# Six shared tiles behind the routed experts, the packed weights converted in nine parts, layer 1 begun in the tail

## The chip, the cores and the metric

The kernel runs on one core of a Trainium2 chip. The metric is the device time of one execution in microseconds (us), the median of several runs.

The engines are named as in the profile: PE (TensorE, matmuls; PEld its weight loads), DVE (VectorE), ACT (ScalarE), POOL (GpSimd), SP (SyncE, which here issues nearly all DMAs). Each works through its own queue in order; semaphores tie them together.

## What is computed

Two layers on x of shape (8, 512, 256), 4096 tokens of 256 numbers, each layer of the form x + attention(norm(x)) + ffn(norm(x)):

```python
xn = _layernorm(x)
x = x + attn0(xn) + ffn0(xn)     # softmax attention, 16 heads; 8 routed experts (top 2 of a softmax) + 1 shared
xn = _layernorm(x)
x = x + attn1(xn) + ffn1(xn)     # gated linear scan over each row of 512; sigmoid router, relu2 experts, shared relu2

# ffn0, one expert, inner width 352
h = silu((x @ w1 + b1) * (x @ w3 + b3));  y = h @ w2 + b2
# attn1: z = sigmoid(x Wz + bz), h~ = x Wh + bh, h[s] = (1-z) h[s-1] + z h~, result sigmoid(h Wg + bg) * h
# ffn1: router on sigmoid(x @ gate.T); latent = x @ fc1.T goes through the chosen experts; shared = relu2(x @ up.T) @ down.T
```

Every product is made as three float16 products (high x high, high x low, low x high), so each operand is split into a float16 high half and a float16 rest ("lo").

## The kernel before

Three phases, each a block of its own with one program per engine: `mix_phase` (layer 0's attention and router), `experts_phase` (layer 0's experts) and `layer1_phase`. Between two blocks every engine waits for the others.

**`experts_phase`** works in tiles of 256 tokens. `over_experts` gives every engine the same order: the head, shared tiles 0 to 10 (`HEAD_TILES` = 16 - `TAIL_TILES`; the last two of them have the stage `TURN`, with `table()` before them, which makes the list of tokens of each routed tile); then a loop over the eight routed experts, each with `new_expert(e)`, a first tile, `after_first(e)`, a loop over its other tiles and `last(e)`; then the tail, the other five shared tiles (stages 0 to 4), and `tail`. An expert has at least two tiles; there are 37 routed tiles here.

In a tile PE makes gate and up in three parts of the inner width (`gate_up`, banks 0 to 2), between them the transposes of the next routed tile's gathered rows (`x_transposes`, bank 3), and then the down products of the tile *before* (`out(i-1)`, banks 4 and 5). ACT adds the first bias (`bias1`, L1608), splits the next tile's transposed rows (`x_part`, L1599) and applies silu twice (`hidden`); DVE makes the product (`gated`, L1691), the low halves of the rows (`x_part`, L1684) and of h, and adds up the tile before into the one buffer `y` (`total_y`, L1707), for which the store before must have landed. SP stores it (`store`, L1467). The weights of an expert are loaded two experts ahead by `load_weights` (three DMAs, L1424 to L1426) and split in parts: `split_in` in the first tile and in `after_first` (L1588 on ACT, L1672 on DVE), `split_out` after the last.

SP's part of `new_expert(e)` loads the next biases (L1430, L1436) and, once the buffers are free, the weights of e+2. SP's part of a routed tile is its store, which waits for `y_ready`; that sum is made by DVE one tile later.

The weights of layer 1 lie packed in one array of 8208 columns (`PACK`). SP loads it in 12 parts of 684 columns (`load_pack`, L1473) in the head, and `pack_part` on ACT (L1623, high half) and DVE (L1754, low half) converts one part in each tile of the head from the second on and in the first two of the tail.

In the tail POOL gathers the routed rows of batch 0 of layer 1, DVE sums them (`first_sums`, stages 2 and 3) and makes the statistics, ACT normalises (`first_normalise`, L1647, stage 4, ahead of `hidden`), PE transposes (`front_transposes`, L1866, end of stage 4), and `tail` on ACT and DVE splits the result. **`layer1_phase`** then runs over the 8 batches; a `step` on PE begins with gate logits, `lat` (latent), `z0`, then `h0`, `z1`, `h1`, the eight `up` products, and so on. For batch b the step also prepares batch b+1: POOL gathers its routed rows (L2106), and DVE adds them in two `sums` (L2256).

Of the kernel before, what the change touches and what calls it, by code (L numbers as in the profile page):

```python
# [20 lines left out]
F16 = mybir.dt.float16  # L21
# [29 lines left out]
TAIL_TILES = 5  # L51
# [1213 lines left out]
class Front:  # L1265

    def __init__(self, nc, ctx, carried):
# [22 lines left out]
        self.tile_out = sb("y", [P, ETOK // P, D])  # L1290

# [10 lines left out]
        self.tile_stored = sig("y_stored", 16)  # L1302


def experts_phase(nc, w, dram, consts, route, packed, front, carried):
# [6 lines left out]
    with ExitStack() as ctx:  # L1312
# [105 lines left out]
        def _(sp):  # L1418
# [3 lines left out]
            def load_weights(e, u):  # L1422

                sp.dma_start(w13_32[:, u, :, :], row(w["w13"], e).rearrange("(c p) n -> p c n", p=P)).then_inc(e_loaded.sem, 16)  # L1424
                sp.dma_start(w2_32[:, u, 0:2, :], row(w["w2"], e)[0:2 * P, :].rearrange("(m p) n -> p m n", p=P)).then_inc(e_loaded.sem, 16)
                sp.dma_start(w2_32[0:HT[2][1], u, 2, :], row(w["w2"], e)[2 * P:H0, :]).then_inc(e_loaded.sem, 16)  # L1426
# [16 lines left out]
            def new_expert(e, u):  # L1443

                if is_int(e, 0):
                    return
                if is_int(e, E + 1):
                    return
                load_biases(e + 1, 1 - u)
                sp.wait_ge(e_loaded.sem, e_loaded.at(e))  # L1450
                sp.nop(nofuse=True)
                sp.wait_ge(e_hi.sem, e_hi.at(e - 1))
                sp.wait_ge(e_lo.sem, e_lo.at(e - 1))
                sp.nop(nofuse=True)
                load_weights(e + 2, u)
# [19 lines left out]
            def tile(i, u, before, stage, to_split=None):  # L1475
# [3 lines left out]
                if stage not in (HEAD, TURN):  # L1479
                    if stage == 1:  # L1480
                        load_turned(HEAD_TILES + 3, HEAD_TILES + 4, i)
                    store(i, dram["y"], HEAD_TILES + stage)
                    if stage + 2 < TAIL_TILES:
                        load_x1(stage + 2, HEAD_TILES + stage + 2)
# [14 lines left out]
                if is_int(i, HEAD_TILES - 1):  # L1499
                    load_pack(PACK_PARTS - 1)  # L1500

            def last(e, u, first):
                if is_int(e, 0):
                    store(HEAD_TILES - 1, dram["y"], HEAD_TILES - 1)
                    sp.wait_ge(carried.x1_stored.sem, carried.x1_stored.at(NB - 1))
                    for t in range(2):
                        load_x1(t, HEAD_TILES + t)
# [3 lines left out]
            def prologue():  # L1511
                sp.dma_start(turned[:, 2], turned_tile(dram["xnT"], 2)).then_inc(turned_loaded[2].sem, 16)
                load_biases(0, 0)
                for n in range(2):
                    load_x1(n, n)

# [66 lines left out]
        def _(act):  # L1583
# [41 lines left out]
            def tile(i, u, before, stage, to_split=None):  # L1625
# [25 lines left out]
            def tail(i, u):  # L1651
                for c in range(DC):
                    act.wait_ge(front.xT_psum.sem, front.xT_psum.at(0, c + 1))
                    act.activation(front.xT_hi[:, c, :], front_bank[c][:, :], ACT.Copy).then_inc(front.xT_hi_s.sem, 1)

# [3 lines left out]
            def after_first(e, u, first):  # L1659
                split_in(e + 1, 1 - u, 1, first)  # L1660

# [6 lines left out]
        def _(dve):  # L1668
# [41 lines left out]
            def total_shared(i, n, loads):  # L1710

                dve.wait_ge(x1_loaded[n % 2].sem, x1_loaded[n % 2].at(loads + n // 2))
                total_y(i, x1_rows[:, n % 2, :, :])

            def total_before(i, before, stage):
                if stage in (HEAD, TURN):
                    total_shared(i - 1, i - 1, 0)
                elif stage in range(1, TAIL_TILES):
                    total_shared(i - 1, stage - 1, (HEAD_TILES - 1) // 2)
# [3 lines left out]
            def tile(i, u, before, stage, to_split=None):  # L1723
# [15 lines left out]
                if stage in (HEAD, TURN) and not is_int(i, 0):  # L1739
                    pack_part(i - 1)  # L1740
                elif stage in range(2):
                    pack_part(HEAD_TILES - 1 + stage)
                elif stage == TAIL_TILES - 3:
                    first_sums(0)
                    first_sums(1)
                elif stage == TAIL_TILES - 2:
                    first_sums(2)
                    first_sums(3)
                    first_statistics()

# [35 lines left out]
            def tail(i, u):  # L1786
# [4 lines left out]
                total_shared(i, TAIL_TILES - 1, (HEAD_TILES - 1) // 2)  # L1791
                first_slots(1)
# [4 lines left out]
            def after_first(e, u, first):  # L1797
                split_in(e + 1, 1 - u, 1, first)

# [12 lines left out]
        def _(pe):  # L1812
# [83 lines left out]
            over_experts(pe, lambda: None, new_expert, tile, after_first, lambda e, u, first: None, table, out)  # L1896
# [9 lines left out]
PACK_PARTS = HEAD_TILES + 1  # L1906
# [6 lines left out]
def layer1_phase(nc, w, dram, consts, route, packed, front, carried, out):  # L1913
# [3 lines left out]
    with ExitStack() as ctx:  # L1917
# [15 lines left out]
        bias = sb("l1_bias", [P, 3 * DC])  # L1933
        neg_bz = sb("neg_bz", [P, DC])
        corr = sb("corr", [P, E])
# [12 lines left out]
        lat_hi, lat_lo = (sb(f"lat_{k}", [P, S], F16) for k in ("hi", "lo"))  # L1948

        sc = sb("l1_sc", [P, TT, E])  # L1950
# [32 lines left out]
        loaded = sig("l1_loaded", 16 * 3)  # L1983
        neg_bz_s = sig("neg_bz_s", 1)
        lg_psum = sig("l1_lg_psum", 1)
        lat_psum = sig("lat_psum", 1)
        z_psum = sig("z_psum", DC)
        h_psum = sig("h_psum", DC)
        sc_s = sig("sc_s", 1)
        zs_s = sig("zs_s", DC)  # L1990
        keep_s = sig("keep_s", DC)
        lat_hi_s = sig("lat_hi_s", 1)
# [71 lines left out]
        def _(sp):  # L2064
            sp.dma_start(bias[:, :], w["bias"]).then_inc(loaded.sem, 16)
            sp.dma_start(corr[:, :], w["corr"].partition_broadcast(P)).then_inc(loaded.sem, 16)
            sp.dma_start(neg_bz[:, :], w["bias"][:, BZ:BZ + DC]).then_inc(loaded.sem, 16)

# [68 lines left out]
        def _(act):  # L2137
            act.wait_ge(loaded.sem, loaded.at(0))
            act.wait_ge(neg_bz_s.sem, 1)
# [40 lines left out]
            def step(b, u, before, more):  # L2180
                act.wait_ge(lg_psum.sem, lg_psum.at(b))
                act.activation(sc[:, :, :], ring("gate")[:, 0:TT * E].rearrange("p (t e) -> p t e", e=E),
                               ACT.Sigmoid).then_inc(sc_s.sem, 1)
                act.wait_ge(lat_psum.sem, lat_psum.at(b))
                act.activation(lat_hi[:, :], ring("lat")[:, :], ACT.Copy).then_inc(lat_hi_s.sem, 1)
# [48 lines left out]
        def _(dve):  # L2234
            dve.wait_ge(loaded.sem, loaded.at(0))
            dve.tensor_scalar(neg_bz[:, :], neg_bz[:, :], -1.0, None, ALU.mult).then_inc(neg_bz_s.sem, 1)

# [129 lines left out]
            def step(b, u, before, more):  # L2367
# [9 lines left out]
                if more:  # L2377
# [5 lines left out]
                if more:  # L2383
                    sums(b + 1, 1 - u, 1)
# [3 lines left out]
                up_square(b, 5)  # L2388
                for n in range(2):
# [28 lines left out]
        def _(pe):  # L2418
# [69 lines left out]
            def step(b, u, before, more):  # L2488
                pe.wait_ge(xT_lo_s.sem, xT_lo_s.at(b))
                if before:  # L2490
                    pe.wait_ge(he_sq_s.sem, he_sq_s.at(b - 1))
                for t in range(TT):
                    tok = slice(t * P, (t + 1) * P)
                    mm = three_products(pe, ring("gate")[:, t * E:(t + 1) * E], lambda c: xT_hi[:, c, tok], lambda c: xT_lo[:, c, tok],
                                        lambda c: part(w_hi, "gate", c, slice(0, E)), lambda c: part(w_lo, "gate", c, slice(0, E)),
                                        range(DC))
                mm.then_inc(lg_psum.sem, 1)
                from_x(ring("lat")[:, :], "fc1", slice(0, LAT)).then_inc(lat_psum.sem, 1)
                from_x(ring("z0")[:, :], "wz", slice(0, P)).then_inc(z_psum.sem, 1)
# [137 lines left out]
```

## Time and profile before

| | us |
|---|---|
| median of 3 runs (lowest, highest) | 1198.26 (1196.45, 1200.08) |
| profiled execution, its own time | 1196.1 |
| its span, first to last instruction | 1194.3 |
| PE busy | 1114.1 (93%) |
| DVE busy | 895.0 (75%) |
| ACT busy | 675.7 (57%) |
| POOL busy | 530.7 (44%) |

The span is that of the profiled execution; its own time has what lies around it, 1.8 us, besides. All times below are us from the start of the span. The experts phase lies at about 453 to 817, its routed experts at about 530 to 780, and layer 1 from 817 on. Idle time of an engine stands in square brackets with what ended it.

### The profile page before, as it was taken

Reading aid. Unit: us, or ns where it says so; the run is one execution under the profiler, and the core shown is the slowest. Engines: PE = TensorE matmul, PEld = TensorE weight load, DVE = VectorE, ACT = ScalarE, POOL = GpSimd, SP = SyncE. Lnnn points to the kernel's source line nnn. Section 1 sums busy time; section 2 is a strip of 40 time slices with the busy share of each in tenths; the row PEclk is TensorE's granted clock in tenths of the full one; section 3 lists DMA queues with packets and bytes.
Section 4 is the critical chain, followed back from the end, with each engine's and each line's share of the span. In section 5 each row is a group of like instructions: output and inputs, shape, how many; then the busy total and the mean of one; then the engine's idle time right before and its main releaser. Section 6 shows DMA issues by size and latency. Waiting matters only on the chain. (4 is left out here: it accounts for less than half of the span.)

```text
span 1194.3 us, 26768 instructions
## 1 busy us (share of the span) xinstructions
PE 1114.1 (93%) x8899; PEld 748.3 (63%) x8931; DVE 895.0 (75%) x2220; ACT 675.7 (57%) x1464; POOL 530.7 (44%) x743
## 2 busy tenths in 40 slices
PE   6799999999899888998999999997999999999998
PEld 3345545555555547888999888983655646646555
DVE  5878898888888766975666666775787876877876
ACT  2355565565565564665656666655564654664653
POOL 6442433434343238654444434332746646547415
PEclk9699999999999999999999999997999999999999
DMA  6448435445333406655422553442241341331211
GB/s 163 108 90 229 99 64 115 98 95 104 69 81 82 98 19 189 218 166 165 124 82 86 152 133 124 123 154 80 89 134 36 108 141 35 106 111 61 93 47 61
DMA packets 105044, 129.36 MB, mean 108 GB/s; under 512 B 14976, under 2 KB 92736, under 8 KB 103936
## 3 DMA queue, kind: packets, MB, share of 16 engines
q1 hardware_dynamic: 93712, 109.08, 34.5%
q0 software_dynamic: 6912, 18.88, 5.5%
q10 hardware_dynamic: 4336, 0.34, 0.3%
q8 instruction: 46, 0.75, 0.3%
q14 instruction: 38, 0.31, 0.1%
HBM read 84.70 MB, written 43.38 MB: 107 GB/s over the span
## 5 line engine op out<-in xcount | busy, mean ns | idle before, releaser
L594 ACT ACTIVATE p<-bank 128x384 f32<-128x384 f32 (+1 forms) x384 | 191.7, 531 | 185.0 <-PE bank L1070 134.9
L826 DVE TENSOR_REDUCE neg_max<-bank 128x1 f16<-128x384 f32 (+3 forms) x352 | 219.7, 640 | 64.2 <-PE bank L1058 56.6
L511 POOL TENSOR_SCALAR_AFFINE_SELECT p<-p 128x256 f32<-128x256 f32 x256 | 104.6, 412 | 233.8 <-ACT p L594 233.2
L1055 PE MATMUL bank<-k_stack,q_stack 96*128 96x384 f16 (+3 forms) x512 | 133.2, 312 | 21.4 <-DVE neg_max L826 13.4
L1531 POOL DMA_INDIRECT fetched<-xn_dram,token_now x80 | 81.3, 1016 | 42.9 <-POOL token_now L1527 30.7
L2121 POOL TENSOR_TENSOR up_lo<-up_sq,up_hi 128x512 f16<-128x512 f32 x32 | 43.9, 1399 | 120.7 <-ACT up_hi L2178 120.7
L2132 POOL TENSOR_TENSOR he_lo<-he_sq,he_hi 128x512 f16<-128x512 f32 x64 | 79.8, 1269 | 36.7 <-ACT he_hi L2221 36.6
L1070 PE MATMUL bank<-q_stack,k_stack 97*128 97x512 f16 (+1 forms) x256 | 91.5, 360 | 2.7 <-ACT p L594 1.0
L1608 ACT ACTIVATE wqkv<-bank,b 128x256 f32<-128x256 f32 (+1 forms) x126 | 58.6, 468 | 51.8 <-PE bank L183 48.4
L1697 DVE TENSOR_TENSOR h_lo<-h,h_hi 128x256 f16<-128x256 f32 x159 | 67.7, 429 | 22.7 <-ACT h_hi L1617 21.8
L1091 PE MATMUL bank<-p,v_aug 128*32 128x512 f32 (+3 forms) x1024 | 83.8, 446 | 0.5 <-POOL p L511 0.5
L1055 PEld LDWEIGHTS bank<-k_stack,q_stack 96*128 96x128 f16 x512 | 45.2, 99 | 59.6 <-DVE neg_max L826 41.9
L181 PE MATMUL bank<-xT,pack_hi 128*128 128x512 f16 x208 | 79.9, 384 | 2.5 <-DVE up_sq L2335 2.5
L182 PE MATMUL bank<-xT,pack_hi 128*128 128x512 f16 x208 | 79.8, 384 | 0.0
L183 PE MATMUL bank<-xT,pack_lo 128*128 128x512 f16 x208 | 79.8, 384 | 0.0
L1615 ACT ACTIVATE h<-wqkv 128x256 f32<-128x256 f32 x159 | 64.9, 408 | 21.8 <-DVE wqkv L1691 16.9
L1058 PE MATMUL bank<-mask_qk,identb 128*128 128x128 bf16 (+1 forms) x321 | 76.7, 239 | 0.0
L1691 DVE SCALAR_TENSOR_TENSOR wqkv<-bank,b,wqkv 128x256 f32<-128x256 f32 (+1 forms) x126 | 58.6, 478 | 23.8 <-ACT wqkv L1608 19.3
L182 PE MATMUL bank<-pack_lo,up_hi 128*128 128x256 f16 x256 | 69.8, 273 | 0.0
L181 PE MATMUL bank<-pack_hi,up_hi 128*128 128x256 f16 x256 | 69.8, 273 | 0.0
L183 PE MATMUL bank<-pack_hi,up_lo 128*128 128x256 f16 x256 | 69.8, 273 | 0.0
L2106 POOL DMA_INDIRECT rows_k<-y_routed_dram,slot x56 | 56.5, 1008 | 27.7 <-issue 15.9
(348 smaller groups left out, 3379.7 us busy)
## 6 DMA issues: line engine op xcount, KB each, us to landing
w_bc<-wT_dram SPq DMA_DIRECT2D x8, 2048.0 KB, 8.3
y_routed_dram<-y SPq DMA_DIRECT2D x37, 256.0 KB
w<-in_w SPq DMA_DIRECT2D x10, 704.0 KB
pack<-in_pack SPq DMA_DIRECT2D x12, 342.0 KB, 4.2
xr<-in_x SPq DMA_DIRECT2D x8, 512.0 KB, 6.7
xn_dram<-xn SPq DMA_DIRECT2D x8, 512.0 KB, 3.0
qk_hi_dram<-qk_hi SPq DMA_DIRECT2D x16, 256.0 KB, 2.7
qk_lo_dram<-qk_lo SPq DMA_DIRECT2D x16, 256.0 KB, 3.0
```

The source lines that it names most:

```text
L181: pe.matmul(out, hi_a(c), hi_b(c), start=first and x == 0, stop=False)
L182: pe.matmul(out, hi_a(c), lo_b(c), start=False, stop=False)
L183: mm = pe.matmul(out, lo_a(c), hi_b(c), start=False, stop=last and x == n - 1)
L511: pool.affine_select(out=diagonal, in_=diagonal, pattern=[[0, 2], [1, P]], compare_op=ALU.is_ge, fill=0.0, base=0, channel_multiplier=-1). ...
L594: act.activation(p32[:, s // GH % 2, s % GH, cols], s_bank[n][:, 0:cols.stop - cols.start], ACT.Exp).then_inc(p_exp.sem, 1)
L826: dve.tensor_reduce(neg_max[:, g % 2, 0:GH * TT].rearrange("p (h t) -> p h t", t=TT)[:, heads[0]:heads[-1] + 1, j], a_bank[c % 2][:, 0:len ...
L1055: pe.matmul(to[:, at * w:(at + 1) * w], q_stack[0:STK, u, h0 + h, j * P:(j + 1) * P], k_stack[0:STK, u, h0 + h, 0:w], start=at == 0, stop= ...
L1058: pe.matmul(diagonal, identb[:, :], mask_qk[:, 0:len(heads), :], start=False, stop=True).then_inc(a_psum.sem, 1)
L1070: mm = pe.matmul(to[:, 0:S - n * P], k_stack[0:AUG, u, h, n * P:(n + 1) * P], q_stack[0:AUG, u, h, n * P:S], start=True, stop=True)
L1091: mm = pe.matmul(out_of(g)[VW * h:VW * (h + 1), k * P:S], v_aug[:, b % 2, k, GH * (g % NG) + h, :], p32[:, g % 2, h, P_OFF[k]:P_OFF[k] + S ...
L1531: pool.indirect_dma_start(fetched[:, u, half, :], None, dram["xn"], bass.IndirectOffsetOnAxis(token_now[:, u, half:half + 1], 0)).then_inc ...
L2132: pool.tensor_tensor(he_lo[:, e, :], he_sq[:, e % EB, :], he_hi[:, e, :], ALU.subtract).then_inc(he_lo_s.sem, 1)
```

## The change

`TAIL_TILES` goes from 5 to 6, so the head has ten shared tiles and the tail six. The packed weights come in nine parts of 912 columns: part e is loaded by SP at the start of `new_expert(e)` (part 0 in head tile 7) and converted in `after_first(e)`. Expert 1's and 2's weights are loaded in two steps, gate and up in tiles 2 and 5, down in tiles 3 and 6, and behind the store of the tile before. In the tail the sums stay at stages 2 and 3, normalising goes to stage 4 of six, behind `hidden`, the transposes to the end of stage 5, and `first_slots(1)` (the slots of batch 1) to stage 4; PE then makes the gate logits, `lat` and `z0` of batch 0 in its `tail` of the experts phase, and ACT the sigmoid of the logits and the latent's high half. Layer 1's step 0 starts with `h0`. In step 0 DVE's two `sums` for batch 1 move to later places. Three small loads of layer 1 (`bias`, `corr`, `neg_bz`) move to SP's prologue of the experts phase.

```diff
-TAIL_TILES = 5
+TAIL_TILES = 6
-PACK_PARTS = HEAD_TILES + 1
+PACK_PARTS = E + 1
@@ experts_phase, SP
             def new_expert(e, u):
+                load_pack(e)
                 load_biases(e + 1, 1 - u)
                 sp.wait_ge(e_loaded.sem, e_loaded.at(e))
...
             def tile(i, u, before, stage, to_split=None):
                 if stage == ROUTED:
                     store(i, dram["y_routed"], i - HEAD_TILES)
                     return
...
-                load_pack(i)
                 load_turned(i + 3, i + 3 + (i + 3) // HEAD_TILES, i)
-                if is_int(i, 1):
-                    sp.wait_ge(b_loaded.sem, b_loaded.at(0))
-                    load_biases(1, 1)
-                    load_weights(1, 1)
-                if is_int(i, 5):
-                    sp.wait_ge(e_loaded.sem, e_loaded.at(0))
-                    load_weights(2, 0)
                 if before is not None:
                     store(i - 1, dram["y"], i - 1)
                     if i + 1 < HEAD_TILES - 1:
                         load_x1(i + 1, i + 1)
-                if is_int(i, HEAD_TILES - 1):
-                    load_pack(PACK_PARTS - 1)
+                if is_int(i, 2):
+                    sp.wait_ge(b_loaded.sem, b_loaded.at(0))
+                    load_biases(1, 1)
+                    load_gate_up(1, 1)
+                if is_int(i, 3):
+                    load_down(1, 1)
+                if is_int(i, 5):
+                    sp.wait_ge(e_loaded.sem, e_loaded.at(0))
+                    load_gate_up(2, 0)
+                if is_int(i, 6):
+                    load_down(2, 0)
+                if is_int(i, 7):
+                    load_pack(0)
@@ experts_phase, ACT: tile
-                if stage == TAIL_TILES - 1:
-                    first_normalise()
                 for m in range(HM):
                     hidden(i, m)
-                if stage in (HEAD, TURN) and not is_int(i, 0):
-                    pack_part(i - 1)
-                elif stage in range(2):
-                    pack_part(HEAD_TILES - 1 + stage)
+                if stage == TAIL_TILES - 2:
+                    first_normalise()
+                if stage == TAIL_TILES - 1:
+                    first_x_high()
@@ ACT and DVE
             def after_first(e, u, first):
                 split_in(e + 1, 1 - u, 1, first)
+                pack_part(e)
@@ DVE: tile
+                elif stage == TAIL_TILES - 2:
+                    dve.wait_ge(front.loaded.sem, front.loaded.at(0))
+                    dve.tensor_scalar(front.neg_bz[:, :], front.neg_bz[:, :], -1.0, None, ALU.mult).then_inc(front.neg_bz_s.sem, 1)
+                    first_slots(1)
+                elif stage == TAIL_TILES - 1:
+                    first_x_low()
@@ PE
+            def tail(i, u):
+                out(i, u)
+                first_products(i)
+
+            def first_products(i):
+                pe.wait_ge(front.xT_lo_s.sem, front.xT_lo_s.at(0))
+                pe.wait_ge(prod_s.sem, prod_s.at(i))
...
+                mm.then_inc(front.lg_psum.sem, 1)
+                from_x(bank[1][:, :], "fc1", LAT).then_inc(front.lat_psum.sem, 1)
+                from_x(bank[2][:, :], "wz", P).then_inc(front.z_psum.sem, 1)
@@ layer1_phase, DVE: step
-                if more:
+                if more and before:
                     sums(b + 1, 1 - u, 0)
                 up_square(b, 1)
                 scan(b, 0)
                 up_square(b, 3)
                 scan(b, 1)
                 if more:
-                    sums(b + 1, 1 - u, 1)
+                    sums(b + 1, 1 - u, 1 if before else 0)
                 for c in range(DC):
                     dve.wait_ge(hT_hi_s.sem, hT_hi_s.at(b, c + 1))
                     dve.tensor_tensor(hT_lo[:, c, :], hT[:, c, :], hT_hi[:, c, :], ALU.subtract).then_inc(hT_lo_s.sem, 1)
                 up_square(b, 5)
+                if more and not before:
+                    sums(b + 1, 1 - u, 1)
```

The head's `pack_part` calls go from DVE's `tile` as from ACT's, and in `layer1_phase` the first three products and their two ACT steps are skipped for batch 0.

## Rows read from the trace of the kernel before

**Rows 1.** By stage: us; busy PE, PEld, DVE, ACT, POOL; PEclk; DMA; GB/s.
```profile
542.00:772.00 230.00, 220.82 (x2006) 201.20 (x2004) 149.59 (x339) 143.37 (x371) 96.00 (x137) 1.00 0.42 122
...
804.00:823.00 19.00, 11.25 (x66) 5.98 (x65) 6.49 (x24) 6.89 (x16) 5.64 (x9) 0.64 0.24 74
```
**Rows 2.** Timeline of ACT, second expert, behind its first tile (start, us, instruction).
```profile
582.89 0.78 ACT L1588 ACTIVATE w_hi<-w 128x704 f16<-128x704 f32 x1
```
**Rows 3.** Timeline of SP, bias loads of experts 1, 2, 3, 8.
```profile
541.53 0.38 SPq L1430 DMA_DIRECT2D b<-in_b  x1
...
586.38 0.38 SPq L1430 DMA_DIRECT2D b<-in_b  x1
...
657.40 0.38 SPq L1430 DMA_DIRECT2D b<-in_b  x1
...
771.60 0.38 SPq L1430 DMA_DIRECT2D b<-in_b  x1
```
**Rows 4.** Timeline of PE, third tile counted from those experts' first.
```profile
540.66 0.28 PE L181 MATMUL bank<-gT_hi,w_hi 128*128 128x256 f16 x1
...
588.31 0.28 PE L181 MATMUL bank<-gT_hi,shared_in 128*128 128x256 f16 x1
...
658.64 0.27 PE L181 MATMUL bank<-gT_hi,w_hi 128*128 128x256 f16 x1
...
773.54 0.27 PE L181 MATMUL bank<-gT_hi,w_hi 128*128 128x256 f16 x1
```
**Rows 5.** Instructions on the tile pack (durations in ns, first and last start).
```profile
L1623 ACT ACTIVATE pack_hi<-pack x12: 756/757/760, 462.2 to 787.3; 128x684 f16<-128x684 f32 x12
L1754 DVE TENSOR_TENSOR pack_lo<-pack,pack_hi x12: 852/856/864, 465.6 to 788.4; 128x684 f16<-128x684 f32 x12
...
DMA to landing us min/median/max: 3.5/4.2/7.4
```
**Rows 6.** Timeline of DVE, second expert, tile behind the first.
```profile
584.83 1.05 DVE L1691 SCALAR_TENSOR_TENSOR wqkv<-bank,b,wqkv 128x256 f32<-128x256 f32 x2
587.17 0.69 DVE L1684 TENSOR_TENSOR gT_lo<-bank,gT_hi 128x512 f16<-128x512 f32 x1 [1.29 <-ACT gT_hi L1599]
```
**Rows 7.** Timeline of PE, its two waits behind a store.
```profile
475.62 0.40 PE L181 MATMUL bank<-shared_out,h_hi 128*128 128x256 f16 x1 [4.52 <-DVE y L1707]
...
554.55 0.28 PE L181 MATMUL bank<-w_hi,h_hi 128*128 128x256 f16 x1 [3.03 <-DVE y L1707]
```
**Rows 8.** Busy time and clock around those two waits.
```profile
474.00:476.00 2.00, 0.38 (x2) 0.28 (x3) 1.19 (x5) 0.00 (x0) 2.00 (x4) 0.65 0.27 104
...
480.00:482.00 2.00, 2.00 (x14) 1.51 (x13) 1.84 (x6) 1.24 (x4) 2.00 (x4) 0.65 0.25 94
...
554.00:556.00 2.00, 1.45 (x14) 1.30 (x15) 2.00 (x6) 0.58 (x2) 0.33 (x1) 1.00 0.44 138
```
**Rows 9.** Timeline of SP, the first store of the head.
```profile
467.07 0.93 SPq L1467 DMA_DIRECT2D y_dram<-y  x1
```
**Rows 10.** Timeline of PE at the seam: last tile, block change, first products.
```profile
802.01 0.27 PE L181 MATMUL bank<-w_hi,h_hi 128*128 128x256 f16 x1
...
808.16 1.12 PE L1866 MATMUL bank<-identf,l_xn 128*128 128x128 f32 x8 [4.01 <-ACT l_xn L1647]
811.20 0.39 PE L181 MATMUL bank<-w_hi,h_hi 128*128 128x256 f16 x1 [1.92 <-DVE y L1707]
...
817.02 0.17 PE L181 MATMUL bank<-pack_hi,xT 128*128 128x8 f16 x1 [1.81 <-PEq L1312]
...
817.66 0.59 PE L181 MATMUL bank<-xT,pack_hi 128*128 128x512 f16 x1
...
822.74 0.39 PE L181 MATMUL bank<-xT,pack_hi 128*128 128x512 f16 x1
```
**Rows 11.** Timeline of ACT, normalising batch 0.
```profile
806.03 2.07 ACT L1647 ACTIVATE l_xn<-x,shift,l_rstd 128x256 f32<-128x256 f32 x4 [3.35 <-POOL shift L1580]
```
**Rows 12.** Timeline of DVE, layer 1, first sum of batch 1.
```profile
829.39 1.67 DVE L2256 SCALAR_TENSOR_TENSOR x<-rows_k,wk,xr 128x256 f32<-128x256 f32 x4 [1.06 <-DMA rows_k<-y_routed_dram,slot]
```

More of the change, by code:

```diff
@@ L1738, in tile @@
                     place(i)
[L1739 to L1743, printed above, removed]
+                if stage == TAIL_TILES - 4:
                     first_sums(0)
                     first_sums(1)
-                elif stage == TAIL_TILES - 2:
+                elif stage == TAIL_TILES - 3:
                     first_sums(2)
@@ L1798, in after_first @@
                 split_in(e + 1, 1 - u, 1, first)
+                pack_part(e)
             def last(e, u, first):
@@ L1894, in after_first, with tail, from_x @@
                     pe.nop(nofuse=True)
-            over_experts(pe, lambda: None, new_expert, tile, after_first, lambda e, u, first: None, table, out)
+            def tail(i, u):
+                out(i, u)
[3 more added lines that the diff above has]
+                pe.wait_ge(prod_s.sem, prod_s.at(i))
+                def from_x(to, name, n):
+                    at, (_, width) = PACK[name]
+                    return three_products(pe, to, lambda c: pack_hi[:, at + c * width:at + c * width + n],
+                                          lambda c: pack_lo[:, at + c * width:at + c * width + n],
+                                          lambda c: front.xT_hi[:, c, :], lambda c: front.xT_lo[:, c, :], range(DC))
+                at = PACK["gate"][0]
+                for t in range(TT):
+                    tok = slice(t * P, (t + 1) * P)
+                    mm = three_products(pe, bank[0][:, t * E:(t + 1) * E], lambda c: front.xT_hi[:, c, tok],
+                                        lambda c: front.xT_lo[:, c, tok], lambda c: pack_hi[:, at + c * E:at + (c + 1) * E],
+                                        lambda c: pack_lo[:, at + c * E:at + (c + 1) * E], range(DC))
+                mm.then_inc(front.lg_psum.sem, 1)
+                from_x(bank[1][:, :], "fc1", LAT).then_inc(front.lat_psum.sem, 1)
+                from_x(bank[2][:, :], "wz", P).then_inc(front.z_psum.sem, 1)
+            over_experts(pe, lambda: None, new_expert, tile, after_first, lambda e, u, first: None, table, tail)
 PACK = {}
@@ L2180, in step @@
             def step(b, u, before, more):
[L2181 to L2185, printed above, removed]
+                if before:
+                    act.wait_ge(lg_psum.sem, lg_psum.at(b))
+                    act.activation(sc[:, :, :], ring("gate")[:, 0:TT * E].rearrange("p (t e) -> p t e", e=E),
+                                   ACT.Sigmoid).then_inc(sc_s.sem, 1)
+                    act.wait_ge(lat_psum.sem, lat_psum.at(b))
+                    act.activation(lat_hi[:, :], ring("lat")[:, :], ACT.Copy).then_inc(lat_hi_s.sem, 1)
                 for c in range(DC):
@@ L2488, in step @@
             def step(b, u, before, more):
-                pe.wait_ge(xT_lo_s.sem, xT_lo_s.at(b))
                 if before:
+                    pe.wait_ge(xT_lo_s.sem, xT_lo_s.at(b))
                     pe.wait_ge(he_sq_s.sem, he_sq_s.at(b - 1))
[L2492 to L2499, printed above, removed]
+                    for t in range(TT):
+                        tok = slice(t * P, (t + 1) * P)
+                        mm = three_products(pe, ring("gate")[:, t * E:(t + 1) * E], lambda c: xT_hi[:, c, tok], lambda c: xT_lo[:, c, tok],
+                                            lambda c: part(w_hi, "gate", c, slice(0, E)), lambda c: part(w_lo, "gate", c, slice(0, E)),
+                                            range(DC))
+                    mm.then_inc(lg_psum.sem, 1)
+                    from_x(ring("lat")[:, :], "fc1", slice(0, LAT)).then_inc(lat_psum.sem, 1)
+                    from_x(ring("z0")[:, :], "wz", slice(0, P)).then_inc(z_psum.sem, 1)
                 pe.wait_ge(sc_s.sem, sc_s.at(b))
```

71 lines of the change are left out of this document (40 added, 31 removed).

## The prediction

> **What bounds the kernel now.** I read the views in this order: busy time by stage, TensorE's waits stage by stage, then the timelines of ScalarE, SyncE (SP), TensorE and VectorE at the places that the change touches. In the routed stage TensorE is busy 220.8 of 230 us at the full clock; the seam to layer 1 is different, 11.3 of 19 us at a mean clock of 0.64 [rows 1]. So a wait put into the routed stage is paid in full, as TensorE has next to no idle time to give back, while work taken out of the seam's chain is gained. The routed stage runs by tiles: TensorE does gate and up of tile i, the transposes of tile i+1, then the down products of tile i-1, and begins tile i+1 only when ScalarE and VectorE have made that tile's transposed rows, which in their queues stand behind everything of tile i.
>
> **The pack parts at the experts.** After the first tile of expert e, ScalarE goes through `after_first`: the second weight split, then, new, `pack_part(e)`, which waits for the DMA of part e. VectorE waits behind it for the high half. At the second expert's first tile the split starts at 582.89 and takes 0.78 [rows 2]: ScalarE stands at the new wait at 583.7. The load that it waits for is issued in `new_expert(e)` on SP, and SP comes there only after storing the previous expert's last tile, whose sum VectorE makes during this same first tile. Before the change that place is the bias load: 586.38 for the second expert [rows 3]. The load is thus *issued* 2.7 us after its consumer begins to wait.
>
> Then: 4.2 us to landing, the median of the twelve 342 KB loads (3.5 to 7.4) [rows 5]. A part is now 912 columns, 456 KB. Bounds: 3.5, the fastest row, and 5.6, the median times 912/684. The queue is calmer here than in the stage where those loads ran, so I stay with 4.2. After it 0.1 to wake, the high half 0.76 x 4/3 = 1.0, the low half on VectorE 0.86 x 4/3 = 1.1 [rows 5], then what VectorE still owes before the third tile can start: two gated products, 1.05, and the low half of the transposed rows, 0.69 [rows 6]. In all 8.2 us from SP's issue to TensorE's restart.
>
> The Trainium skill's page "DMA: Bandwidth & Descriptors" (Anatomy of one DMA) fits a transfer at 2.0 us plus its bytes at 436 GB/s, there for loads issued by GpSimd; for 456 KB that gives an estimate of 3.1 us, and the sum below would be 9 us smaller by it. The same page (Rules for kernel authors) says to issue a DMA early and wait on it late, and this edit does the reverse.
>
> TensorE meanwhile works on: the second tile's gate and up products and the first tile's down products need nothing from behind the wait. It reaches the third tile at 588.31, 1.9 us after the issue [rows 4, 3], and loses 8.2 - 1.9 = 6.3 us. So at the second, fourth, sixth and eighth expert (the last: issue 771.60, next tile 773.54). At the third, fifth and seventh the issue comes later, at 657.40 against 658.64, and the loss is 8.2 - 1.2 = 7.0. At the first expert SP has stored and reloaded more beforehand: issue 541.53, third tile 540.66, loss 8.2 + 0.9 = 9.1. Sum: 4 x 6.3 + 3 x 7.0 + 9.1 = 55.3 us. One idle of before disappears inside the first of these: TensorE's 3.03 us behind a store at 554.55 [rows 7], since that store's weights land while everybody waits. Leaves **+52.3**.
>
> **The clock.** Such idles are 6 us and more. The trace has one of 4.5 us, ending at 475.62 [rows 7]: the granted clock was 1.00, full, before it and half (1.2 GHz) when work resumed, until some 1.4 us into the stretch from 480, so 5.8 us of work ran at half speed and 2.9 were lost. After the 3.03 us idle that ended at 554.55 the clock stayed 1.00 [rows 8]. Bounds for eight stalls: 0, and 8 x 4.6 = 37 from the seam, where half speed holds from the out products at 811.20 (18 matmuls, 3.8 us) to 822.74 [rows 10], about 9.2 us of work. The stalls are longer than the one that paid 2.9, so I go near 8 x 2.9 = 23 but not all the way, as the fall need not come each time: **+18**.
>
> **The head.** Before, SP issues expert 1's weights (704, 256 and 96 KB) in tile 1 ahead of the first store, which goes out at 467.07 behind them [rows 9]; VectorE may not overwrite `y` until it landed, and TensorE idles the 4.52 us to 475.62 [rows 7] and loses the 2.9 to the clock. After the change the store goes first, gate and up follow in tile 2, down in tile 3. Each then has a tile of some 6 us ahead of the next store's need: **-7.4**. The pack parts taken out of the head tiles free ScalarE and VectorE there, at a place where TensorE is busy without a gap; worth nothing, as the biases are made in time already. Part 0, loaded in tile 7 for tile 8, has the table's matmuls and a tile to land: nothing. Three more small loads in the prologue replace the first pack load in SP's queue: nothing. One tile moved from head to tail costs the same in either place.
>
> **The tail.** Before: the last tile's gate and up products end at 802.0 (the next row is the out product at 802.01), and `h0` of layer 1 starts at 822.74: 20.7 us [rows 10]. In it lie 4.01 us of waiting for the normalised rows, 1.92 for VectorE's sum, 1.81 at the change of blocks, and half-speed work. After: statistics and normalising stand one tile earlier, so the transposes find their rows. ScalarE's normalising (2.07 us [rows 11]) now ends as the last tile's products end, so the last biases, hidden parts and the sum that frees the output banks come 4.4 us later. From the last gate product: down products of the tile before 2.1 and transposes 1.1, wait to 4.4 for that sum, last down products 2.0, gate logits 0.64 (24 matmuls, 817.02 to 817.66 [rows 10]), two products of six at 0.22 each 2.6, block change 1.0. That is 10.7: a gain of 10.0. The sigmoid's table load, 1.3 us in layer 1's start before, now runs under the products.
>
> In layer 1 the gather of batch 1 still starts after the block change; VectorE waited 1.06 us for it, to 829.39 [rows 12]. Its sums now stand after the second scan, which I put 13 us after `h0`, so the 1.06 goes; but the router's first results come only after the block change and `z1` waits some 0.7 longer for the latent's low half, and the second sum now stands just ahead of the up products' low halves, which TensorE needs 3 us later. Together +0.3: **-9.7** for the tail.
>
> **The sum.** +52.3 + 18 - 7.4 - 9.7 = +53.2. The profiled execution spans 1194.3 and took 1196.1, so 1249.3; its own time lies 2.2 us (0.2%) under the median of the runs. I predict **1249**, as the profile has the terms.
>
> **Rivals.**
> 1. *The stalls come, the clock holds.* For it: the 3.03 us idle without a fall. Against: the 4.5 us one. 1249 - 18 = 1231. Chance 0.20.
> 2. *The load hides and the kernel gets faster.* Only head and tail then count: 1196.1 - 17.1 = 1179. It decides where a boundary costs under 17.1/8 = 2.1 us, that is if SP issued the load 4.2 us earlier than the bias load stands now, before 582.2. For it: ScalarE idles in every tile. Against: SP is held by a store whose sum is only made in that tile. 0.06.
> 3. *The head gains nothing.* The 704 KB load of tile 2 delays the store of tile 2 as the whole 1056 KB did that of tile 0. 1249 + 7.4 = 1256. 0.10, as the next store comes a tile later.
> 4. *Slower loads.* 5.6 us to landing: 8 x 1.4 = 11 more, and the clock's full 23: 1265. 0.12.
>
> My forecast has 0.50; 0.02 is left for no change. About 0.3% is what a measurement of this kernel can tell from none. Slower 0.92, same 0.02, faster 0.06. The range runs from the fastest landings without a fall of the clock, 1249 - 5.6 - 18 = 1225 less 3 for what existing idles take up, 1222, to slow landings with most of the clock's bound, 1275; it leaves out rival 2 and the worst clock.
>
> **What would show it.** Right: eight waits of ScalarE for the pack's DMA, 7 us each and 10 at the first; TensorE idle 6 to 9 us ahead of each expert's third tile (of the next expert's first, where it has two); half clock behind them; no idle of 4 us in the head; the transposes and the first `lat` and `z0` products ahead of the block change without waits over 2 us. Wrong: pack loads issued before ScalarE's split, or TensorE busy as before in the routed stage. The forecast fails if SP's order of events at an expert is not the one I read.

## The result and the profile after

The changed kernel takes 1247.46 us in the median (1245.87 to 1249.51), the kernel before 1198.59: the ratio is 1.041, 95% interval 1.040 to 1.042. The profiled execution of the changed kernel took 1244.8 us with a span of 1243.1, 48.8 more than before.

Begin with what the engines wait for in the stretch from the mix phase to layer 1 (engine, line, what it waits for: us in total, times, longest).

```profile
ACT pack_hi L1650 <- DMA pack<-in_pack: 58.7, 8, 10.6
DVE pack_lo L1789 <- ACT pack_hi L1650: 58.7, 8, 10.5
...
PE bank L181 <- DVE gT_lo L1717: 51.4, 8, 9.7
```

Eight waits of ScalarE for the packed weights, and under them eight of TensorE, one at each expert. One of them, at the second expert, in order of time. ScalarE and SP around it (start, us, instruction, idle before and its releaser):

```profile
581.70 0.78 ACT L1615 ACTIVATE w_hi<-w 128x704 f16<-128x704 f32 x1
589.00 0.96 ACT L1650 ACTIVATE pack_hi<-pack  x1 [6.53 <-DMA pack<-in_pack]
```

```profile
585.26 0.38 SPq L1494 DMA_DIRECT2D pack<-in_pack  x1
585.83 0.37 SPq L1450 DMA_DIRECT2D b<-in_b  x1
```

ScalarE stands at the wait from 582.5. SP issues the load at 585.26, 2.8 us later, in the place where the bias load stood [rows 3]. It lands 3.7 us on, and TensorE goes on at 593.18. The same moment on TensorE, with the third expert's, and then the instructions on the tile `pack` (durations in ns):

```profile
587.00 0.27 PE L183 MATMUL bank<-shared_out,h_lo 96*128 96x256 f16 x1
593.18 0.39 PE L181 MATMUL bank<-gT_hi,shared_in 128*128 128x256 f16 x1 [5.90 <-DVE gT_lo L1717]
...
671.39 0.39 PE L181 MATMUL bank<-gT_hi,w_hi 128*128 128x256 f16 x1 [6.33 <-DVE gT_lo L1717]
```

```profile
L1494 SPq DMA_DIRECT2D pack<-in_pack x9: 383/384/501, 498.9 to 812.4; - x9
L1650 ACT ACTIVATE pack_hi<-pack x9: 948/962/963, 512.9 to 816.1; - x8, 128x912 f16<-128x912 f32 x1
L1789 DVE TENSOR_TENSOR pack_lo<-pack,pack_hi x9: 1096/1108/1110, 514.3 to 817.4; - x8, 128x912 f16<-128x912 f32 x1
...
DMA to landing us min/median/max: 3.6/3.7/4.8
```

The routed stage, a stretch of the same 230 us as in [rows 1], and a microsecond behind the first stall (us; busy PE, PEld, DVE, ACT, POOL; clock; DMA; GB/s):

```profile
542.00:772.00 230.00, 198.72 (x1713) 176.90 (x1712) 130.39 (x292) 125.58 (x320) 81.45 (x117) 0.92 0.35 107
543.00:544.00 1.00, 1.00 (x7) 0.69 (x5) 0.08 (x1) 0.47 (x1) 0.00 (x0) 0.50 0.13 46
```

TensorE was busy 220.8 us of such a stretch at a clock of 1.00; now it is busy 198.7 at 0.92, and behind the stall the granted clock is the lower level, 1.2 GHz. From 540.53 the matmuls are 0.21 us apart until 544.77, and 0.11 from there on. Over the eight stalls some 30.7 us of work ran like that; at full clock it takes half the time, so 15.4 us were lost.

The other places: the table in the head and the end (both TensorE), then VectorE's last placements in the head and its two sums in layer 1's first step, and POOL's work beside the second of these.

```profile
499.91 5.06 PE L1923 MATMUL bank<-in_column,in_lane 128*128 128x116 f16 x64 [3.99 <-issue]
```

```profile
856.02 0.27 PE L181 MATMUL bank<-w_hi,h_hi 128*128 128x256 f16 x1
...
857.99 1.04 PE L1903 MATMUL bank<-identf,l_xn 128*128 128x128 f32 x8
...
860.23 0.28 PE L181 MATMUL bank<-w_hi,h_hi 128*128 128x256 f16 x1 [1.20 <-DVE y L1740]
```

```profile
497.86 1.83 DVE L1794 TENSOR_SCALAR in_column<-bv_row,xT 128x116 f16<-128x116 f16 x8
...
878.92 1.65 DVE L2302 SCALAR_TENSOR_TENSOR x<-rows_k,wk,xr 128x256 f32<-128x256 f32 x4
...
882.28 3.47 DVE L2302 SCALAR_TENSOR_TENSOR x<-rows_k,wk,x 128x256 f32<-128x256 f32 x4
```

```profile
882.83 3.93 POOL L2170 TENSOR_TENSOR up_lo<-up_sq,up_hi 128x512 f16<-128x512 f32 x3 [6.11 <-ACT up_hi L2226]
```

At the end the transposes have no wait where before they had 4.01, and from the last gate and up product (856.0) to `h0` (865.90) it is 9.9 us instead of 20.7 [rows 10]. But the table waits 3.99 us and runs mostly at the lower clock (0.57 from 500 to 504), which it did not before, and layer 1's second sums take twice as long as its first. "issue" as the end of that wait means that the profile names no releaser. TensorE there waits for the last square behind them (waits from the tail's last products to the end of layer 1's first step):

```profile
PE bank L181 <- DVE up_sq L2381: 4.1, 2, 3.3
```

The span by stretches, between rows that both timelines have; the shared tile that moved from the head to the end (54 matmuls at 0.109 us, 5.9 us) is taken out of both:

| stretch | before | after | difference | predicted |
|---|---|---|---|---|
| start of the shared tiles (run variation) | 453.8 | 452.5 | -1.3 | 0 |
| shared tiles to the table's end | 60.5 | 52.6 | -7.9, less the tile: -2.0 | -7.4 |
| to the last gate and up products (stalls, clock, lost idles) | 287.8 | 350.9 | +63.2, less the tile: +57.3 | +70.3 |
| to `h0` | 20.7 | 9.9 | -10.8 | -10.0 |
| layer 1, first step to its combined experts | 41.0 | 46.3 | +5.3 | +0.3 |
| the rest of layer 1 | 330.6 | 330.9 | +0.3 | 0 |
| sum | | | +48.8 | +53.2 |

### The profile page after: what moved, and what is told of

Its sections match the earlier page's. It is cut to its first block and busy times, and to the rows that moved or that the text cites. A ratio compares the mean times of both kernels' runs of the same rounds, so it can differ in the third digit from the quotient of the medians.

```text
span 1243.1 us, 26827 instructions
## 1 busy us (share of the span) xinstructions
PE 1122.6 (90%) x8899; PEld 754.6 (61%) x8931; DVE 898.3 (72%) x2217; ACT 676.2 (54%) x1461; POOL 524.3 (42%) x743
## 5 line engine op out<-in xcount | busy, mean ns | idle before, releaser
L181 PE MATMUL bank<-gT_hi,w_hi 128*128 128x256 f16 (+1 forms) x228 | 66.7, 293 | 35.5 <-DVE gT_lo L1717 34.0
L1558 POOL DMA_INDIRECT fetched<-xn_dram,token_now x80 | 80.0, 1000 | 42.9 <-POOL token_now L1554 30.7
L1635 ACT ACTIVATE wqkv<-bank,b 128x256 f32<-128x256 f32 x129 | 59.4, 468 | 59.3 <-PE bank L183 59.0
L1724 DVE SCALAR_TENSOR_TENSOR wqkv<-bank,b,wqkv 128x256 f32<-128x256 f32 x129 | 59.9, 478 | 42.5 <-ACT wqkv L1635 42.5
L1566 POOL COPY xg<-fetched 128x512 f32<-128x512 f32 x38 | 24.2, 636 | 138.1 <-PE bank L1854 76.0
L181 PE MATMUL bank<-gT_hi,shared_in 128*128 128x256 f16 (+1 forms) x228 | 64.9, 284 | 17.4 <-DVE gT_lo L1717 17.4
```

The lines of the kernel that those rows point to most:

```text
L181: pe.matmul(out, hi_a(c), hi_b(c), start=first and x == 0, stop=False)
L1558: pool.indirect_dma_start(fetched[:, u, half, :], None, dram["xn"], bass.IndirectOffsetOnAxis(token_now[:, u, half:half + 1], 0)).then_inc ...
```

## The experiments

The theory to be tested: eight loads, issued behind a store that waits for the tile in work, cost 51.4 us of waiting and 15.4 of clock, less some 9 of small idles that vanish under them. All kernels but pack_alone are edits of the changed kernel. Rivals: the conversion costs wherever it stands; the loads' traffic costs wherever it is hidden; the clock costs nothing beside the waiting. Each ratio is against the kernel before in the same series (medians 1197.7, 1198.5 and 1196.6).

| kernel | us | ratio | 95% interval |
|---|---|---|---|
| early_load | 1199.5 | 1.0018 | 0.9998 to 1.0038 |
| late_convert | 1201.2 | 1.0030 | 1.0013 to 1.0047 |
| busy_pe | 1232.3 | 1.0292 | 1.0271 to 1.0314 |
| pack_alone | 1248.1 | 1.0428 | 1.0408 to 1.0447 |
| head_load | 1193.1 | 0.9951 | 0.9937 to 0.9965 |
| later_load | 1190.7 | 0.9925 | 0.9912 to 0.9939 |
| rest_alone | 1195.4 | 0.9978 | 0.9964 to 0.9992 |
| later_all | 1183.2 | 0.9863 | 0.9848 to 0.9878 |
| act_queue | 1191.9 | 0.9951 | 0.9933 to 0.9969 |
| later_places | 1183.2 | 0.9895 | 0.9879 to 0.9910 |
| later_sums | 1186.8 | 0.9921 | 0.9908 to 0.9935 |

**Loads one expert earlier (early_load).**

```
 def new_expert(e, u):
-    load_pack(e)
+    load_pack(e + 1)
 ...
-if is_int(i, 7):
-    load_pack(0)
+if i in (7, 8):
+    load_pack(i - 7)
```

> The changed kernel, but each of the nine loads of the packed weights is issued one expert earlier: part 0 at head tile 7, part 1 at head tile 8, part e+1 when expert e begins (the last expert loads a part of padding). Everything else, the conversions at the experts too, stands as in the changed kernel. Theory of the waits: ScalarE finds every part in place, its eight waits of 6.5 to 10.6 us (58.7 in the sum of waits) vanish, TensorE's eight stalls (51.4 us above the gaps of before) and the half clock behind them (about 15) go with them, and the small idles of the routed tiles, about 8 us, come back: 1247.5 - 58.7 = 1189 us, 1184 to 1196. Rival, the conversion itself and the bigger parts' traffic beside the experts are what costs: nothing vanishes but a little of the waiting, and it stays above 1230. Rival, the waits cost but the clock does not come back: about 1204.

Measured 1199.5 us: ScalarE waits for no part and the stalls are gone, 48 us below the changed kernel, so the wait and not the conversion was the bulk. But it is 10 us more than expected. From the first to the last transposes of the routed tiles it is 257.7 us, against 246.7 before and 296.6 in the changed kernel. TensorE's waits there, and one of VectorE's at the seventh expert:

```profile
PE bank L181 <- DVE y L1740: 7.8, 4, 3.7
PE bank L181 <- DVE gT_lo L1717: 4.4, 4, 1.8
```

```profile
757.44 0.76 DVE L1740 TENSOR_TENSOR y<-bank,b 128x256 f32<-128x256 f32 x2 [4.57 <-DMA y_routed_dram<-y]
```

VectorE's sum of a tile waits for the tile before to be stored, and that store stands behind the packed part, the biases and the weights. TensorE's waits are only 3.9 us more than before (14.3 against 10.4 from 513 to 771). The larger part of the 11 us is the clock: behind three of these waits, of 3.67, 1.77 and 2.32 us, the matmuls are 0.21 us apart for 13.0 us in all, which is 6.5 us lost. Before, the routed stage had the full clock, 1.00 [rows 1]; here the mean of the stretch is 0.97.

**Conversions at the end of the expert (late_convert).** `pack_part(e)` moves from `after_first` to `last` on ScalarE and VectorE; the loads stay.

> The changed kernel with the loads where they are (issued when the expert begins), but each part is converted after the last tile of its expert, behind the split of the down weights, instead of behind the first tile. Theory of the waits: by then the part has long landed, so no wait: 1189 us, and up to 9 more if the 0.96 us of ScalarE and 1.1 us of VectorE delay the first tile of the next expert (8 times about 1): 1187 to 1198. Rival, conversion work or traffic costs wherever it stands: above 1230.

1201.2 us. ScalarE's waits for the parts sum to 0.2 us: the stalls can be taken away from the reader's side too. Missed from above again, and the routed stretch is again 257.6. Here the low half of the transposed rows is what TensorE waits for most, 8.5 us in seven waits: the conversion now stands ahead of the next expert's first tile. But the load stands in front of the store here too, and this run does not part the two.

**Filled stalls (busy_pe).**

```
 def after_first(e, u, first):
     if not is_int(e, 0):
         pe.wait_ge(e_lo.sem, e_lo.at(e - 1))
         pe.nop(nofuse=True)
+        for _ in range(20):
+            pe.matmul(bank[6][:, :], w13_hi[u][:, 0, 0:P],
+                      w13_hi[u][:, 0, 0:512], start=True, stop=True)
```

> The changed kernel with all its waits, plus 20 matmuls 128x512 whose result nobody reads, on TensorE behind the first tile of each of the eight experts: about 4.3 us of work at full clock in place of part of the stall of 5.6 to 9.7 us. Theory: of the stall's price about 15 us in sum is the half clock behind it; TensorE idles then 1.3 to 2 us at seven experts and about 5 at the first, the clock stays up behind most of them, and the time falls by 11 to 15 us: 1232 to 1237. Rival, the clock behind the stalls costs nothing beside the waiting, since ScalarE and VectorE set the pace there: 1247. Rival, the added work lies on the path: up to 1247 + 8 x 4.3 = 1282.

1232.3 us, 15.2 less than the changed kernel (14.0 by the ratios) for 20 x 8 matmuls more. ScalarE still waits 58.0 us for the parts. Two of TensorE's waits, the first and second expert's, and the stage:

```profile
541.73 0.39 PE L181 MATMUL bank<-gT_hi,w_hi 128*128 128x256 f16 x1 [5.79 <-DVE gT_lo L1717]
...
594.08 0.28 PE L181 MATMUL bank<-gT_hi,shared_in 128*128 128x256 f16 x1 [1.55 <-DVE gT_lo L1717]
```

```profile
542.00:768.00 226.00, 216.66 (x1848) 185.88 (x1847) 134.86 (x302) 129.93 (x332) 84.28 (x120) 0.99 0.39 111
```

Behind 1.55 us of idle the first matmul takes 0.28, full speed; behind 5.79 still 0.39. From the end of the first stall to the last gate and up products it is 301.9 us instead of 315.4: the 13.5 us that come back are the 15.4 lost in the changed kernel less the 1.9 that the first stall still costs. So the clock has a price of its own beside the waiting, and the rivals by which it holds or costs nothing both fall.

**The packed weights alone (pack_alone).** The kernel before with nine parts instead of twelve, loaded in `new_expert(e)`, converted in `after_first`; nothing else of the change.

> The kernel before, with one part of the change alone: nine parts of the packed weights instead of twelve, loaded when an expert begins and converted behind its first tile (part 0 at head tile 7), and no part at the head or the end. Tail, head order and layer 1 stand as before. Theory of the waits: this part alone costs 51.4 + 15.4 - 8.1 = 58.7, less what the head's lighter ScalarE and VectorE give (0 to 3): 1198.6 + 57 = 1256, 1250 to 1260, above the changed kernel, whose other parts give back about 10. Rival, the other parts of the change (six tiles at the end, layer 1's first products and sums) hold a share of the loss: below 1247.

1248.1 us: +50, not +57, though TensorE's eight waits sum to 50.6. Most of the difference comes back in the head: shared tiles to the table's end take 53.6 us, 6.9 less than before, without the new order of loads. Of the wait of 4.52 us for a sum of `y` [rows 7] this is left:

```profile
472.47 0.28 PE L181 MATMUL bank<-shared_out,h_hi 128*128 128x256 f16 x1 [1.05 <-DVE y L1704]
```

The weights still stand ahead of the first store here. Taking the packed parts out of the head is enough to end the idle; whether their transfers or their conversions made it is not shown.

**All loads in the head (head_load), and loads behind the first store (later_load).**

```
 def new_expert(e, u):
-    load_pack(e)
 ...
-if is_int(i, 7):
-    load_pack(0)
+if i in range(PACK_PARTS):        # head_load
+    load_pack(i)
```

```
 def new_expert(e, u):
-    load_pack(e)
 ...
-over_experts(sp, ..., lambda e, u, first: None, last, ...)
+over_experts(sp, ..., lambda e, u, first: load_pack(e + 1), last, ...)   # later_load
```

> The changed kernel with its conversions at the experts, but with all nine parts of the packed weights loaded in head tiles 0 to 8, one each, none at the experts. With the loads one expert earlier (1199.5 us, ratio 1.002) the stalls went, but the routed tiles took 257.7 us from the first to the last of their transposes, where before has 246.7. Theory of the traffic: the 456 KB stand in front of the first tile's store of y, VectorE's sum waits for that store and TensorE for the sum; without loads at the experts the stretch is back at 247 to 250, and the time is 1188 to 1194 if the head takes the loads for nothing, up to 1201 if the head's wait of before (7.4 us with its clock) comes back. Rival, the conversion itself (0.95 and 1.1 us) delays the routed tiles: the stretch stays at 255 to 258.

> The changed kernel, but part e+1 is loaded behind the store of expert e's first tile (part 1 behind the tile that turns to the experts), an expert ahead of its use and behind the biases, the weights and that store in the queue. Theory of the traffic: the store is no longer behind the packed part, the stalls of the changed kernel are gone too, the routed stretch takes 247 to 251 us, and the time is 1188 to 1193. Rival, the conversion itself costs: the stretch stays at 255 to 258, and the time near 1199.

1193.1 and 1190.7 us. The routed stretch is back at 247.4 and 249.5, with the conversions still there: the conversion costs next to nothing behind the first tile, and early_load's 10 us came from the transfer's place in front of the store, the clock behind the waits included. The 2.8 us that later_load has over before are about the 3.1 us that it loses to the lower clock behind one idle of 3.67 us. At the seventh expert VectorE's sum now waits 2.14 us, where early_load had 4.57 (17.6 against 22.8 us over seven experts):

```profile
751.83 0.76 DVE L1739 TENSOR_TENSOR y<-bank,b 128x256 f32<-128x256 f32 x2 [2.14 <-DMA y_routed_dram<-y]
```

later_load keeps everything of the change but when the load is issued, and is 56.8 us faster than the changed kernel (58.0 by the ratios); the sum of stalls, clock and lost idles in the table above is 57.3.

**ScalarE issues its own load (act_queue).**

```
 def new_expert(e, u):                                   # ScalarE
+    if not is_int(e, 0) and not is_int(e, E + 1):
+        cols = bass.ds(e * PACK_PART, PACK_PART)
+        act.dma_start(pack32[:, cols], w["pack"][:, cols]).then_inc(pack_loaded.sem, 16)
     if not is_int(e, 0):
         act.wait_ge(b_loaded.sem, b_loaded.at(e))
```

> The changed kernel, but part e is issued by ScalarE itself, from its own queue, as it begins expert e, some 6 us ahead of the conversion, instead of by SP behind the store of the last expert's last tile, which waits for VectorE's sum. Size, place in the work and conversion are the same. Theory of the order: the transfer takes 3.6 to 4.8 us from issue to landing, so it lands ahead of its reader; the eight stalls of TensorE go, what stays is the traffic beside the weights and the store: 1190 to 1203 us. Rival, the size of the part decides (456 KB can not be hidden within one tile): ScalarE still waits 3 us or more at each expert, and the time stays above 1215.

1191.9 us. The second expert's load goes out at 571.37 and its conversion starts at 577.74 with no wait:

```profile
571.37 0.39 ACTq L1630 DMA_DIRECT2D pack<-in_pack  x1
...
577.06 0.78 ACT L1614 ACTIVATE w_hi<-w 128x704 f16<-128x704 f32 x1
577.74 0.95 ACT L1652 ACTIVATE pack_hi<-pack  x1
```

The same bytes for the same tile, 6.4 us ahead of the reader instead of 2.8 behind: the order on SP, not the size, made the stalls.

**The rest without the packed weights (rest_alone).** Six tiles at the end, layer 1's first products and sums and the head's new order as in the change; eleven parts, loaded and converted at the head tiles and the first two of the end.

> The change without its move of the packed weights: six shared tiles at the end, layer 1's first products and sums, and the head's new order of loads stand, but the weights are packed in eleven parts, loaded and converted at the head tiles and the first two tiles of the end, as before does it in twelve. By the trace of the changed kernel the end gives 10.8 us, layer 1's first step costs 5.3 and the head gives about 2.5: 1198 - 8 = 1190; with the head's wait of before and its clock back, 1193 to 1198. Rival, by the two medians with the packed weights at the experts (1248.1 alone, 1247.5 with the rest) the rest is worth nothing: 1197 to 1199.

1195.4 us, a gain of 0.2%, and not the 1190 of the first forecast. The end gives what it gave in the changed kernel, but the head takes 58.3 us with a tile less, and there the table waits 4.97 us and five more waits for VectorE sum to 3.5. The wait for the sum of `y` is only 0.8 of these: with the packed parts still in the head, the new order of loads ends that idle too.

**Two more edits (later_all, later_places, later_sums)**, on top of later_load: later_places has the first (the placements spread over seven head tiles), later_sums the second (layer 1's second sums behind the last square), later_all both:

```
-if stage == HEAD and i < PLACED_BY_DVE // PLACED_A_TILE:
+if stage == HEAD and i < PLACED_BY_DVE // PLACED_A_TILE - 1:
     place(i)
-for n in range(PLACED_A_TILE * i, PLACED_A_TILE * (i + 1)):
+for n in range((64 * i + 6) // 7, (64 * i + 70) // 7):
 ...
 up_square(b, 5)
-if more and not before:
-    sums(b + 1, 1 - u, 1)
 for n in range(2):
     up_low(b, n)
 up_square(b, 7)
+if more and not before:
+    sums(b + 1, 1 - u, 1)
```

> The loads behind the first tile's store, and two more edits: VectorE's 64 placements spread over head tiles 0 to 6 (nine or ten each) instead of 0 to 7, and layer 1's second sums of the first step behind the last square of the up products instead of ahead of the two low parts before it. Theory: the table's matmuls no longer wait for the placements of tile 7 (3.9 us and half clock for 64 matmuls, together about 5), and the first step of layer 1 loses its wait of 3.3 us, of which 2 to 3.3 come back: 7 to 8 us below the same kernel without them. Rival, both waits only make room for the next one, the sum of tile 7 or the experts' products of layer 1: 0 to 3 us below it.

> The loads behind the first tile's store (1190.7 us), and of the two further edits only the one in the head: the 64 placements spread over head tiles 0 to 6. Theory: the wait of 4.1 us ahead of the table's matmuls and their half clock go, 4.5 to 5 us: 1185.5 to 1186.5. Rival, the later edit alone made the 7.5 us of both: 1190.

> The loads behind the first tile's store (1190.7 us), and of the two further edits only the one in layer 1: the second sums of the first step behind the last square. Theory: from the first product of h to the combined experts 46.3 us become 43.2, the rest stands: 1187 to 1188. Rival, the edit moves the wait to the next step: 1190.5.

1183.2 us with both, 1183.2 with the placements alone and 1186.8 with the sums alone. In ratios, both together are 0.62% below later_load and the placements alone 0.30%, 3.6 us, against 4.5 to 5 expected. The sums alone are within the uncertainty of nothing (0.9921 against 0.9925), though the stretch that they were meant for is 43.2 us instead of 46.3 in their profile; what they add to the placements is 0.32%. The size of this edit by itself stays open. The profiles differ for another reason besides: behind the idle at the first expert, 3.67 us in later_load, 3.18 and 3.19 in later_all and later_places, only later_load fell to the lower clock, and neither edit explains these 3.1 us. In later_all the table has its old speed:

```profile
500.45 3.47 PE L1922 MATMUL bank<-in_column,in_lane 128*128 128x116 f16 x64 [0.30 <-DVE wqkv L1723]
```

In layer 1's first step TensorE's wait of 3.3 us for the square is gone, and a shorter one, behind the sums at their new place, has come:

```profile
PE bank L181 <- DVE he_sq L2404: 1.9, 1, 1.9
```

later_all beats both kernels, the one before by 1.4% and the changed one by 5.2% (0.9863 over 1.0409).

## Why the prediction was right, and where its steps were not

The total, +53.2 us forecast and +48.9 measured, is nearer than its terms. That 1249 lies only 1.5 us above the median is partly luck, as it was added up from a profiled run 2.5 us under the median of before.

- **Issue behind the consumer**: as predicted. 2.8 us late at the second expert (2.7 forecast), 1.3 us after the issue TensorE is idle at the third (1.2), 0.9 before it at the first (0.9). act_queue and later_load show that this order is the cause.
- **Size of the stalls**: 55.3 forecast, 51.4 measured. The mis-sized piece is the landing, 4.2 from the head's loads; it was 3.7 at the experts, and eight times the 0.5 us are the 4 that are missing. The estimate of 3.1 by the Trainium skill's fit for loads issued by GpSimd ("DMA: Bandwidth & Descriptors", Anatomy of one DMA) was too low by 0.6; the 3.7 decides. The Trainium skill's rule of issuing early and waiting late (same page, Rules for kernel authors) agrees with act_queue, which issued 6.4 us ahead and did not wait.
- **"One idle of before disappears"**: -3.0 forecast, about -9.5 measured (66.8 of stalls and clock, 57.3 in the stretch). Nearly all the small waits of the routed tiles for sums, rows and issue are taken up: before they sum to 10.4 us from 513 to 771, nearly all of it in the three rows below (the kernel before), and in the changed kernel only 1.6 is left from 513 to 830. That the stores and gathers land while everybody waits is the likely reason.

```profile
PE bank L181 <- DVE y L1707: 4.0, 2, 3.0
PE bank L181 <- issue: 3.3, 7, 0.8
PE bank L181 <- DVE gT_lo L1684: 2.7, 4, 1.2
```

- **The clock**: +18 forecast, 15.4 by the rows; busy_pe, which shortens the stalls, gives back 13.5 of it. The fall came at all eight stalls.
- **The head**: -7.4 forecast, -2.0 measured. The idle and its half clock went as said, and by rest_alone the new order is enough for that. The step that failed is "One tile moved from head to tail costs the same in either place": that tile stood between the last placements, `place(7)`, and the table. Without it VectorE's last placements end at 499.7, the table's 64 matmuls start at 499.91 and run mostly at the lower clock, 5.06 us instead of 3.48. The profile names no releaser for the wait; that it is the placements, later_all shows, which spreads them and has 47.7 us for this stretch where later_load has 52.7. And "worth nothing" for the packed parts that leave the head failed too: pack_alone shows that their leaving alone ends the idle which I had put down to the weights' place.
- **The end**: -10.0 forecast, -10.8 measured.
- **Layer 1's first step**: +0.3 forecast, +5.3 measured. I had looked at the low halves behind the second sums and at the time when TensorE needs them, but not at the last square behind those, for which TensorE's expert products wait 3.3 us; nor did I see that POOL would be at work beside the sums. Moving the sums took 3.1 of it back in the profile.

The misses in the head and in layer 1 made it slower, those in the idles and landings faster; they cancel to 4 us.

## What to carry to other kernels

A load put at the point where its data is wanted "next" is late if its queue stands behind something that the same consumer makes: look up what precedes it on the issuing engine, and issue it earlier (6.4 us ahead of the reader were enough in act_queue), and behind a store that others wait for (later_load). A hidden transfer still has a place in the queue, and in front of the store it cost some 10 us here. When a tile is moved, ask whose delay it covered at its old place.

## What the runs showed of the hardware

The four second sums of layer 1's first step, 1.65 us before the change, took 3.47 beside three subtractions of POOL, and in later_all 4.68 beside four (the kernel before, then later_all):

```profile
835.60 1.65 DVE L2256 SCALAR_TENSOR_TENSOR x<-rows_k,wk,x 128x256 f32<-128x256 f32 x4
...
826.60 4.68 DVE L2302 SCALAR_TENSOR_TENSOR x<-rows_k,wk,x 128x256 f32<-128x256 f32 x4
```

```profile
825.35 5.66 POOL L2170 TENSOR_TENSOR up_lo<-up_sq,up_hi 128x512 f16<-128x512 f32 x4 [6.11 <-ACT up_hi L2226]
```

In the changed kernel the last two of the four, which start beside POOL's first and second subtraction, take 1.38 and 1.37 us, and the first subtraction 1.34; without POOL beside it a sum takes 0.41. The Trainium skill ("SBUF — State Buffer", SBUF: two separate sides) says that VectorE, in an instruction with two inputs from SBUF, and GpSimd take turns at a shared pair of ports, one whole instruction at a time; these rows agree.

The length of a single idle did not settle what the clock did next. Behind 3.03 us in the kernel before and 3.18 in later_all the granted clock stayed at 1.00; behind 3.03 in head_load it was 0.58 in the first microsecond, and behind 1.77 in early_load 0.67 in the microsecond from 690.5.

The same 456 KB from SP took 3.7 us to land in the changed kernel, where it was issued ahead of the biases and the weights, but 7.3 in the median of later_load, behind 1056 KB of weights and a store, and 4.0 from ScalarE's queue.
